# A rounding ladder on VectorE in place of a sign from ScalarE, in the quantisers of a ternary-weight FFN

**Profile.** One profiled execution on the slowest core, in us unless ns is written; L12 is line 12 of the kernel. 1 busy time (PEld: TensorE's weight loads), 2 busy tenths in 40 slices (PEclk: granted clock), 3 DMA queues, 4 the chain that ended last, 5 costly groups with the idle time before them and its releaser, 6 DMA issues. The chain is left out here.

```text
span 16294.4 us, 87361 instructions; the slowest of 8 cores (16204.6 to 16294.4 us)
## 1 busy us (share of the span) xinstructions
PE 6249.8 (38%) x25317; PEld 2504.5 (15%) x25317; DVE 5945.3 (36%) x8678; ACT 2240.3 (14%) x2324; POOL 488.9 (3%) x846
## 2 busy tenths in 40 slices
PE   0013455555523234191052445555551333428024
PEld 0001111111110132040010111111110022204001
DVE  3633122222223654356601212222223365345641
ACT  0001121212101011021100111222210101112000
POOL 0030000000000000000000000000000000000000
PEclk9996655555556655595586655555555665559568
DMA  5533332222134100433114222222213400142311
GB/s 72 202 116 43 44 47 48 46 48 47 40 39 74 58 1 13 40 111 49 63 49 80 36 48 44 51 44 51 44 36 35 99 26 1 24 57 96 54 57 49
DMA packets 762244, 887.74 MB, mean 54 GB/s; under 512 B 446478, under 2 KB 657630, under 8 KB 715190
## 3 DMA queue, kind: packets, MB, share of 16 engines
q1 hardware_dynamic: 702022, 641.19, 15.7%
q0 software_dynamic: 59760, 240.97, 10.8%
HBM read 578.84 MB, written 294.16 MB: 54 GB/s over the span
## 5 line engine op out<-in xcount | busy, mean ns | idle before, releaser
L2247 PE MATMUL f_pD<-f_v,f_wd 128*128 128x512 bf16 x2048 | 575.4, 415 | 1931.4 <-DMA f_wd<-h_wdq 1927.4
L2076 PE MATMUL f_pG<-f_xq,f_wg 128*128 128x512 bf16 x2048 | 779.1, 380 | 738.7 <-DMA f_wu<-h_wuq 738.7
L2079 PE MATMUL f_pU<-f_xq,f_wu 128*128 128x512 bf16 x2048 | 778.9, 380 | 0.0
L850 DVE TENSOR_SCALAR b_kw<-b_qkt,relcols 64x128 bf16<-64x128 bf16 x512 | 127.6, 249 | 1315.1 <-PE b_pscB L886 1313.7
L895 ACT ACTIVATE b_aslab<-b_pscA 128x1024 bf16<-128x1024 f32 x512 | 524.3, 1024 | 486.6 <-PE b_pscA L886 225.4
L875 PE MATMUL b_pscA<-b_qkt,b_kw 64*128 64x512 bf16 (+2 forms) x832 | 384.1, 547 | 452.6 <-DVE b_kw L852 392.2
L2247 PEld LDWEIGHTS f_pD<-f_v,f_wd 128*128 128x128 bf16 x2048 | 179.3, 102 | 2327.5 <-issue 2222.1
L895 ACT ACTIVATE b_aslab<-b_pscB 128x1024 bf16<-128x1024 f32 x512 | 522.7, 1021 | 69.9 <-PE b_pscB L886 67.5
L895 ACT ACT_TABLE_LOAD x32 | 41.1, 1283 | 3536.3 <-PE b_pscA L886 3536.3
L1017 PE MATMUL b_pscA<-b_aslab,b_vah 128*65 128x512 bf16 x1376 | 443.4, 486 | 0.0
L959 PE MATMUL b_ptp<-sb_ident,b_h4t 128*128 128x128 bf16 x512 | 135.5, 265 | 786.4 <-DVE b_stg L943 618.9
(11 more groups left out here) (392 smaller groups left out, 13689.9 us busy)
## 6 DMA issues: line engine op xcount, KB each, us to landing
h_gu<-f_gu POOLq DMA_DIRECT2D x64, 1024.0 KB, 4.2
f_gul<-h_gu SPq DMA_DIRECT2D x64, 1024.0 KB, 4.8
h_strip<-b_aslab SPq DMA_DIRECT2D x416, 100.8 KB, 5.0
b_h4t<-h_strip SPq DMA_DIRECT2D x512, 69.0 KB, 1.9
p_wc<-wgT SPq DMA_DIRECT2D x16, 2048.0 KB, 10.2
p_wc<-wuT SPq DMA_DIRECT2D x16, 2048.0 KB, 10.2
p_wc<-wdT SPq DMA_DIRECT2D x64, 512.0 KB, 3.6
a_xc<-x SPq DMA_DIRECT2D x32, 1024.0 KB, 4.8
```

The costliest lines, as they stand in the source:

```text
L2076: tensor.matmul(pG[n % 2][:, q * 512:(q + 1) * 512], wgb[sg4 % 2][:, wcol:wcol + 128], xsl, start=(ich == 0), stop=(ich == NCH - 1))
L2079: ins = tensor.matmul(pU[n % 2][:, q * 512:(q + 1) * 512], wub[sg4 % 2][:, wcol:wcol + 128], xsl, start=(ich == 0), stop=(ich == NCH - 1))
L2247: ins = tensor.matmul(pD_[:, qt * 512:(qt + 1) * 512], wdb[n % 2][:], v2slab[:, oc * T + qt * 512:oc * T + (qt + 1) * 512], start=(oc == 0 ...
```

**Old kernel.**

| | before |
|---|---|
| time, median of 3 runs (range) | 16,323.36 us (16,292.88 to 16,352.65) |
| the profiled execution's own time | 16,295.93 us |
| its span, slowest of 8 cores (fastest) | 16,294.4 us (16,204.6) |
| PE busy | 6,249.8 us (38%) |
| DVE (VectorE) busy | 5,945.3 us (36%), 8,678 instructions |
| ACT (ScalarE) busy | 2,240.3 us (14%), 2,324 instructions |
| DMA, mean over the span | 54 GB/s |

**Task.**

```python
def _act_quant(x):
    scale = 127.0 / jnp.clip(jnp.max(jnp.abs(x), axis=-1, keepdims=True), 1e-05)
    xq = jnp.clip(jnp.round(x * scale), -128.0, 127.0) / scale
    return x + jax.lax.stop_gradient(xq - x)

def _bitlinear(x, w):
    return jnp.einsum('bsi,oi->bso', _act_quant(x), _weight_quant(w))
gate = jax.nn.silu(_bitlinear(x, w_gate))      # 1024 -> 4096
up = _bitlinear(x, w_up)                       # 1024 -> 4096
return _bitlinear(gate * up, w_down)           # 4096 -> 1024
...
# --- layer 0 ---
x = x + s * g
# --- layer 1 ---
xn = _layernorm(x, axis=-1)
s = _L1_attn_ref(xn, ...)
g = _silu(_L1_ffn_ref(xn, ...))
x = x + s * g
```

**Modification.** A helper `round_ladder` takes over the rounding in both stages. After the cast to int32 and back and the subtraction, it compares the remainder with +-A/2 and adds or takes away A, for A in (32, 16, 8, 4, 2) in the first stage and (16, 8, 4, 2) in the second; two comparisons with +-0.5 and their difference then stand where the clamp and the sign stood. The result is v - d + (the last two comparisons' difference). All of it is on VectorE, and ScalarE has no part in it any more. The ladder's second scratch tile is `gw` in the first stage and `gul`, the buffer of the loaded chunk, in the second, so the wait for the next load moves from the first multiplication to the chunk's last add. In the first stage the wait for `xc` moves from the chunk's next-to-last step to its last. Stores for debugging are off in the timed kernel and left out here.

```diff
+    def round_ladder(vector, v, d, p1, p2, dst, stages, ti=None):
+        vector.drain()
+        if ti is not None:
+            vector.tensor_copy(ti, v)
+            vector.drain()
+            vector.tensor_copy(p1, ti)
+            vector.drain()
+            vector.tensor_tensor(d, v, p1, ALU.subtract)
+        else:
+            vector.tensor_copy(d, v)
+        for A in stages:
+            vector.drain()
+            vector.tensor_scalar(p1, d, A / 2.0, None, ALU.is_gt)
+            vector.tensor_scalar(p2, d, -A / 2.0, None, ALU.is_lt)
+            vector.drain()
+            vector.scalar_tensor_tensor(d, p1, -float(A), d, ALU.mult, ALU.add)
+            vector.drain()
+            vector.scalar_tensor_tensor(d, p2, float(A), d, ALU.mult, ALU.add)
+        vector.drain()
+        vector.tensor_scalar(p1, d, 0.5, None, ALU.is_ge)
+        vector.tensor_scalar(p2, d, -0.5, None, ALU.is_le)
+        vector.drain()
+        vector.tensor_tensor(p1, p1, p2, ALU.subtract)
+        vector.drain()
+        vector.tensor_tensor(p2, v, d, ALU.subtract)
+        vector.drain()
+        return vector.tensor_tensor(dst, p2, p1, ALU.add)
...
@@ first rounding stage
                             if ch >= 2:
-                                sync.wait_ge(c.S('dxv'), b0['dxv'] + 2 * ch - 3)
+                                sync.wait_ge(c.S('dxv'), b0['dxv'] + 2 * (ch - 1))
...
                             vector.tensor_tensor(q_d[:], gw[:], lsb[:], ALU.mult)
-                            vector.drain()
-                            vector.tensor_copy(q_ti[:], q_d[:])
-                            vector.drain()
-                            vector.tensor_copy(q_f[:], q_ti[:])
-                            vector.drain()
-                            vector.tensor_tensor(q_d[:], q_d[:], q_f[:], ALU.subtract)
-                            vector.drain()
-                            vector.tensor_scalar(q_sg[:], q_d[:], 0.5, -0.5, ALU.min, ALU.max)
-                            vector.drain()
-                            c.inc(vector.tensor_tensor(q_d[:], q_d[:], q_sg[:], ALU.subtract), 'dxv', 1)
-                            vector.wait_ge(c.S('dxs'), b0['dxs'] + ch + 1)
-                            vector.drain()
-                            c.inc(vector.tensor_tensor(xq1[:, ch * T:(ch + 1) * T], q_f[:], q_sg[:], ALU.add), 'dxv', 1)
+                            c.inc(round_ladder(vector, q_d[:], q_f[:], q_sg[:], gw[:],
+                                               xq1[:, ch * T:(ch + 1) * T], (32, 16, 8, 4, 2),
+                                               ti=q_ti[:]), 'dxv', 2)
                     blk.vector(s_vector)
-                    def s_scalar(scalar):
-                        for ch in range(NCH):
-                            scalar.wait_ge(c.S('dxv'), b0['dxv'] + 2 * ch + 1)
-                            c.inc(scalar.activation(q_sg[:], q_d[:], AT.Sign), 'dxs', 1)
-                    blk.scalar(s_scalar)
@@ second rounding stage
                             if oc >= 1:
-                                sync.wait_ge(c.S('dxv'), b0['dxv'] + 3 * (oc - 1) + 1)
+                                sync.wait_ge(c.S('dxv'), b0['dxv'] + 3 * oc)
                             c.inc(sync.dma_start(out=gul[:], in_=h_gu.ap()[oc]), 'dal%d' % (oc % 2), 16)
...
-                            c.inc(vector.tensor_tensor(q_d[:], gul[:], rhob[:], ALU.mult), 'dxv', 1)
...
+                            vector.tensor_tensor(q_d[:], gul[:], rhob[:], ALU.mult)
+                            c.inc(round_ladder(vector, q_d[:], q_f[:], q_sg[:], gul[:],
+                                               v2slab[:, oc * T:(oc + 1) * T], (16, 8, 4, 2),
+                                               ti=q_ti[:]), 'dxv', 3)
```

More of the change, by code:

```diff
@@ L151, in build_nc @@
                            ("zs1", [NSEQ, 16, T], F32),
+                           ("xq1", [NSEQ, NCH, 128, T], BF16),
                            ("g1", [NSEQ, NCH, 128, T], F32)]:
@@ L2019, in s_vector, with s_gp @@
                             vector.tensor_tensor(q_d[:], gw[:], lsb[:], ALU.mult)
-                            vector.drain()
-                            vector.tensor_copy(q_ti[:], q_d[:])
-                            vector.drain()
-                            vector.tensor_copy(q_f[:], q_ti[:])
-                            vector.drain()
-                            vector.tensor_tensor(q_d[:], q_d[:], q_f[:], ALU.subtract)
-                            vector.drain()
-                            vector.tensor_scalar(q_sg[:], q_d[:], 0.5, -0.5, ALU.min, ALU.max)
-                            vector.drain()
-                            c.inc(vector.tensor_tensor(q_d[:], q_d[:], q_sg[:], ALU.subtract), 'dxv', 1)
-                            vector.wait_ge(c.S('dxs'), b0['dxs'] + ch + 1)
-                            vector.drain()
-                            c.inc(vector.tensor_tensor(xq1[:, ch * T:(ch + 1) * T], q_f[:], q_sg[:], ALU.add), 'dxv', 1)
-                    blk.vector(s_vector)
-                    def s_scalar(scalar):
-                        for ch in range(NCH):
-                            scalar.wait_ge(c.S('dxv'), b0['dxv'] + 2 * ch + 1)
-                            c.inc(scalar.activation(q_sg[:], q_d[:], AT.Sign), 'dxs', 1)
-                    blk.scalar(s_scalar)
+                            c.inc(round_ladder(vector, q_d[:], q_f[:], q_sg[:], gw[:],
+                                               xq1[:, ch * T:(ch + 1) * T], (32, 16, 8, 4, 2),
+                                               ti=q_ti[:]), 'dxv', 2)
+                    blk.vector(s_vector)
+                    if DBG:
+                        def s_gp(gp):
+                            c.wait(gp, 'dxv')
+                            for ch in range(NCH):
+                                c.inc(gp.dma_start(out=dbg['xq1'].ap()[s, ch],
+                                                   in_=xq1[:, ch * T:(ch + 1) * T]), 'dbg', 16)
+                            c.wait(gp, 'dbg')
+                        blk.gpsimd(s_gp)
                 pa.close()
```

**Outcome.** Change in run time: +17.2%.

| | before | after |
|---|---|---|
| time, median of 10 runs each (range) | 16,297.11 us (16,245.59 to 16,352.65) | 19,090.93 us (19,036.94 to 19,144.14) |
| ratio, 95% interval | | 1.1717 [1.1695, 1.174] |
| span of the profiled execution, slowest core | 16,294.4 us | 19,047.6 us |
| PE busy | 6,249.8 us | 6,253.0 us |
| DVE busy | 5,945.3 us | 8,553.2 us |

The kernel is slower by 2,794 us; by the interval of the ratio, by 2,762 to 2,836 us. The forecast was 19,195 us, in a range of 19,080 to 19,320.

The account below looks back on a forecast made before the run. VectorE alone was taken to bound both rounding stages: 64 chunks x 35.4 us (2,266 us) plus 16 chunks at 37.8 us (605 us) added 2,871 us to 16,323, so 19,194 us; predicted 19,195 us, range 19,080 to 19,320.

Parts of the forecast that it names:

- VectorE alone sets the pace: Both rounding stages: TensorE idle (0.00 us busy in 160 and 500 us), so all added VectorE time comes out at the end.
- A ladder step at 7.27 us: Both rounding stages: two undrained comparisons (1.23 + 1.30) plus two scalar_tensor_tensors (4.74); four steps a chunk in the second, five in the first.
- The scalar_tensor_tensor at tensor_tensor's price: In the ladder steps: no row of this size existed, so tensor_tensor's 2.37 us from start to start was taken.
- The rival with tensor_scalar's price (18,475 us): Ladder steps: 672 scalar_tensor_tensors at 1.30 us would save 1.07 us each, some 719 us, giving 18,475 us; one chance in ten.
- The load made visible, at 5.0 us a chunk: Second rounding: the chunk's buffer becomes scratch, so each of 64 loads stands open, 4.8 us to landing, near 5.0 with hand-overs.
- The loads of the first rounding, forecast to stay hidden: First rounding, 16 chunks: loads have two buffers of their own and stay hidden, adding no time.
- The tail at +1.4 us a chunk: Both roundings: gains a comparison (1.23) and subtraction (2.37), loses the 2.23 us wait for ScalarE's sign; net 1.4 us.
- The matmul stages unchanged: Matmul stages behind the rounding stages: claimed unchanged, adding nothing to the forecast time.
- A rise of some tenth through slower matmuls: Rival set with an experiment: lower granted clock in matmul stages; without ladder steps, time near 16,400 us; no chance given.

**Why the kernel became slower, and where the prediction stood.**

The main cause is the ladder's own work on VectorE, in stages in which no other engine computes anything. In two variants of the kernel after, the second stage's loads were issued early again, under VectorE's work. With the ladder's 336 steps this kernel took 18,810 us, without them 16,424 us: 2,386 us, 85% of the rise of 2,794 us. That is 7.1 us a step, and the trace shows 7.17 us. The runs split the whole rise:

| part | measured by | us |
|---|---|---|
| 336 ladder steps | 18,810 - 16,424, with and without the steps, loads hidden | 2,386 |
| exposed load of each chunk in the second stage | 16,726 - 16,424, load late and hidden, no steps | 302 |
| new tail in place of clamp, sign and add | 16,424 - 16,320, no steps and load hidden, against the kernel before | 104 |
| sum | measured rise 2,794 (2,762 to 2,836) | 2,792 |

The kernel after enters none of the three differences, so their sum is a check: the parts add up without overlap. The median of the kernel before was 16,297 us in the runs beside the kernel after and 16,320 us in the runs beside the variants, so some 23 us of the agreement are open.

Point by point:

- In both rounding stages VectorE alone sets the pace, and all time added there comes out at the end: right. TensorE is busy for 0.00 us in both, before and after, and the two stages grew by 2 x (297 + 1,113) = 2,820 us, which is the whole rise within its interval.
- A ladder step at 7.27 us: 0.10 us too long. Two comparisons without a drain between them were priced at 1.23 + 1.30 us; they take 2.43 us from the first start to the next instruction, because the second starts 1.14 us after the first. Over 336 steps that is 34 us.
- The scalar_tensor_tensor at tensor_tensor's price: right, 2.29 us. It was taken without a row of its own and without a reason, so this step was a good guess and not a derivation. The rival with tensor_scalar's price (18,475 us) falls. In the Trainium skill, page "VectorE: DVE Perf Modes", section "The perf-mode tier table", an f32 tensor_tensor of 2,048 elements takes 2,293 ns at the engine's single rate, and tensor_scalar 1,227 ns at the double rate. The reason stands there under "Why `tensor_tensor` can't do 2×_2P or 4×": the double rate for f32 needs both read ports for one tensor, and a tensor_tensor needs the second port for its second tensor. This case's trace agrees on both times, with 2,292 ns and 1,220 to 1,227 ns. The table does not list scalar_tensor_tensor; the trace puts it with the two-tensor operations, at 2,292 ns.
- The load made visible, at 5.0 us a chunk: right in mechanism and price. The trace of the kernel after shows 62 new waits of 5.0 us, 311 us in all. With another tile as scratch, and the load so issued early again, the kernel took 304 us less, each time reckoned against the kernel before of its own runs. The forecast counted 64 loads as new, but the first one of each sequence already stood open in the kernel before, so it was 10 us too long here.
- The loads of the first rounding, forecast to stay hidden: right. VectorE waits for them 92.9 us after and 92.5 us before, in both cases only at the head of each sequence's stage.
- The tail at +1.4 us a chunk: right. Without steps and with the load hidden a chunk takes 16.91 us against 15.56, 1.35 us more, and the kernel 104 us more than before, where 80 x 1.4 = 112 us were forecast. Its pair of comparisons too is 0.10 us cheaper than priced, but the wait for ScalarE was worth less than the 2.23 us taken off for it. Without that wait VectorE would have been sooner by 2.16 us, since 0.07 us of it stand ahead of any drained instruction. Taking the sign away from ScalarE saved no time: this wait went, and 1.1 + 2.4 us of work came in its place.
- The matmul stages unchanged: right. The stage with the gate and up products took 628 us before and 629 us after, and TensorE's busy time is 6,253.0 us against 6,249.8. The mean granted clock was 0.649 on the profiled core before and 0.625 to 0.630 on the cores after, but that is the longer time without matmuls, in which the records read 0.50 (the lower of the clock's two levels, 1.2 GHz): 16,294 us at 0.649 and 2,753 us at 0.50 give a mean of 0.627, an estimate from these figures. A rise of some tenth through slower matmuls was tested as a rival: without the ladder's steps the time should then have come to 103 us over the kernel before, and it came to 406, which the load and the tail explain.

The forecast of the rise, 2,871 us, was 77 us above the measured 2,794. The mis-sized steps (34 us), the two loads counted too often (10 us) and the tail (80 x 0.05 = 4 us) make 48 us of it; the remaining 29 us are less than the half-width of the interval, 37 us. Another 26 us of the 104 us between 19,195 and 19,091 us come from the kernel before, 16,323 us in the runs that the forecast had and 16,297 in all ten. All of these went the same way, and the measured time lies only 11 us above the lower end of the range.

**What to carry to other kernels.**

In a stage in which one engine works alone, count its instructions and its waits: the time from start to start, times the number of chunks, came to 2,871 us here, and to 2,823 once the undrained pairs are priced by their start-to-start distance and the waits that stood open already are left out, against the measured 2,794. Scratch that reuses an input buffer has a price of its own: it holds the next load back until the last use, here 5.0 us on each of 62 chunks, and a tile that was idle anyway gave it back. A hand-over to another engine of 2.2 us was cheaper here than the two instructions that replaced it.

**What was not expected of the hardware.**

Two tensor_scalar instructions of 128x2048 f32 in a row, with no drain between them, start 1.14 us apart though each is recorded as 1.22 to 1.23 us long. With a drain, in the kernel before, a tensor_scalar of the same size starts 1.30 us ahead of the next instruction (7593.04 to 7594.34). By these rows a pair without the drain is cheaper by 0.16 us than one with it: the 0.07 us that stand idle between drained records are gone, and the two records overlap by another 0.09 us. No run changes the drain alone.
